# Four attention layers over 32 images: wider tiles, shift rows by query half, another bank for two layers' maxima, and a new order of steps

### What does this kernel compute?

```python
def layer0(x):                       # one head, width 128
    xn = group_norm(x, 8)
    q, k, v = xn @ Wq, xn @ Wk, xn @ Wv          # + biases
    return softmax(q @ k.T * 128**-0.5) @ v @ Wp + xn
def layer1(x):                       # eight heads, width 16
    h = group_norm(x, 32)
    q, k, v = split_heads(h @ wq, h @ wk, h @ wv)
    return softmax(q @ k.T * 16**-0.5) @ v @ wp + x
def layer2(x):                       # one head, width 128
    h = instance_norm(x)
    return x + softmax(q(h) @ k(h).T * 128**-0.5) @ v(h)
def layer3(x):                       # linear attention, q and k of width 16
    Qn, Kn = l2_norm(Q(x)), l2_norm(K(x))
    return gamma * (V.sum() + Qn @ (Kn @ V)) / (N + Qn @ (Kn.sum() + eps))
```

### What was edited?

- Products of 2, 16, 17 or 32 rows or columns on `P_CHAIN` are widened to 65 or 128 (zero padding, or rows whose result is set to zero), except for the sums of layers 0 and 2.
- The maxima of layers 0 and 2 are written to `P_HEAD`; one counter, `head_read`, counts the reads of that bank by the maxima and the heads' exponentials.
- The heads' maxima are taken in the order of the query halves; the shift row is built and sent four times per image instead of twice.
- The sums of layers 0 and 2 are inverted for each half straight from PSUM, and DMAs spread the reciprocals over 128 partitions into `fsum`; the gather, the copy on ScalarE and the spreading matmuls are gone.
- The order of all steps is a new table; the first four and last three images have tables of their own. Steps on GpSimd and VectorE that shared a name have places of their own.

```diff
+WIDE = HALF_C + 1
-PERIOD = 205.571
+PERIOD = 178.615
-MAX_READER = dict(m_max="m_max_read", f_max="f_max_read")
+MAX_READER = dict(m_max="m_max_read")
+HEAD_READER = dict(s_scores="s_exp", f_max="f_max_read")
...
+        def max_place(k):
+            g, h, a, t, kh = k // (4 * T), k // (2 * T) % 2, k // T % 2, k // 2 % (T // 2), k % 2
+            return 2 * g + a, T // 2 * h + t, kh
...
+        def times(i):
+            if i < len(EARLY):
+                return EARLY[i]
+            return LATE[i - images] if images - i <= len(LATE) else TIME
...
-            def m_row(b, g):
-                sp.wait_ge(sem.chain, chain_left("m_neg", b, g))
-                sp.dma_start(f32(qs[SHIFT_ROW::HEAD_ROWS, 2 * g:2 * g + 2, :]), f32(neg[:, g, :]))\
-                    .then_inc(sem.m_row, 16)
+            def m_row(b, r):
+                sp.wait_ge(sem.chain, chain_left("m_neg", b, r))
+                for a in range(2):
+                    row = 32 * (r % 2) + T * a
+                    sp.dma_start(f32(qs[SHIFT_ROW::HEAD_ROWS, 2 * (r // 2) + a, half(r % 2)]),
+                                 f32(neg[row:row + T, r // 2, :])).then_inc(sem.m_row[r], 16)
...
-                for part in range(2):
-                    row = FULL_ROW[layer] + part
-                    sp.dma_start(f32(zrow[row:row + 1, :]), f32(f_rz2[layer][:, part, :]))\
-                        .then_inc(f.row, 16)
+                sp.wait_ge(sem.chain, chain_left("f_recip", b, h, layer))
+                for j in range(4):
+                    part = slice(h * HALF + j * C, h * HALF + (j + 1) * C)
+                    row = f_rz[32 * j:32 * j + 1, h, :].rearrange("a (x n) -> a x n", x=1)
+                    sp.dma_start(fsum[:, part], row.broadcast_to([1, C, C])).then_inc(f.row[h], 16)
...
-                dve.reduce_max(f_mx[layer][:, v:v + 1], P_MAX[:, :], AX.X).then_inc(sem.max_read, 1)
+                dve.reduce_max(f_mx[layer][:, v:v + 1], P_HEAD[:, :], AX.X).then_inc(sem.head_read, 1)
...
-                dve.tensor_tensor(f_num[:, q], f_num[:, q], P_CHAIN[:, :], ALU.mult)\
-                   .then_inc(sem.chain, 1)
+                dve.tensor_tensor(f_num[:, q], f_num[:, q], fsum[:, q], ALU.mult)\
+                   .then_inc(f.div, 1)
...
-                max_free("f_max_read", b, v, layer)
+                head_free("f_max_read", b, v, layer)
                 for k in range(2):
-                    last = mm(P_MAX[:, half(k)], f_q[layer][0][:, tile(v)],
+                    last = mm(P_HEAD[:, half(k)], f_q[layer][0][:, tile(v)],
...
-                mm(P_CHAIN[0:G1 * T, 0:C], mx1[:, g, :], mat("neg_ident")).then_inc(sem.m_t, 1)
+                mm(P_CHAIN[0:WIDE, 0:C], mx1[:, r % 2, :], mat("ident")).then_inc(sem.m_t, 1)
...
-                if u == 0 and r % 2 == 0:
-                    pe.wait_ge(sem.m_row, b.at(PER.m_row, 16 * (r // 2 + 1)))
-                if r or u:
-                    pe.wait_ge(sem.s_p, b.at(PER.s_p, 2 * T * r + u))
+                if u == 0:
+                    pe.wait_ge(sem.m_row[r], b.at(PER.m_row, PER.m_row))
+                head_free("s_exp", b, r, u)
...
-                mm(P_CHAIN[:, :], spread_r[:, :], zrow[0:SPREAD, half(h)]).then_inc(sem.o_rb, 1)
+                mm(P_CHAIN[:, :], spread_r[:, :], zrow[:, half(h)]).then_inc(sem.o_rb, 1)
...
-            def f_spread(b, h, layer):
-                f, r = full(layer), slice(FULL_ROW[layer], FULL_ROW[layer] + 2)
-                if h == 0:
-                    pe.wait_ge(f.row, b.at(PER.f_row, 32))
-                chain_free("f_divide", b, h, layer)
-                mm(P_CHAIN[:, :], ones_r[r, :], zrow[r, half(h)]).then_inc(f.rb, 1)
...
-                    last = mm(P_CHAIN[0:D3 + 1, tile(t)], t_dn[:, 4 * h + t, :], mat("ident"))
+                    wide = slice((D3 + 1) * (4 * h + t), (D3 + 1) * (4 * h + t) + WIDE)
+                    last = mm(P_CHAIN[0:WIDE, tile(t)], t_dn_flat[:, wide], mat("ident"))
```

More of the change, by code:

```diff
@@ L174 @@
-    t_scale=[849.817],
-    t_turn=[862.257, 863.812],
-    t_turned=[850.439, 857.281],
-    t_out=[868.788, 872.209],
-    t_leave=[857.903, 865.989],
-    store=[910.151])
+    load=[0.01],
+    g_stat=[3.84],
+    g_average=[16.121],
+    g_var=[16.505],
+    g_apply=[20.309],
+    f_qk=[30.628, 532.795, 35.47, 535.718, 42.658, 538.432, 46.248, 541.244],
+    f_hi=[31.809, 533.976, 37.231, 536.899, 43.965, 539.613, 47.554, 542.424],
+    f_lo=[33.214, 535.381, 38.705, 538.304, 45.369, 541.018, 50.072, 543.829],
@@ new lines @@
+    f_value=[48.873, 543.743, 53.486, 547.26],
+    f_keep=[51.616, 544.963, 54.706, 548.48],
+    f_vlo=[53.783, 546.19, 57.498, 549.707],
+    f_max=[67.009, 544.727, 71.35, 552.178, 76.083, 554.243, 80.324, 563.938, 85.998, 571.848,
+        88.236, 575.943, 98.954, 578.161, 101.744, 580.404],
+    f_max_read=[68.08, 545.517, 72.264, 552.967, 76.877, 557.164, 81.348, 564.727, 86.96, 572.957,
+        89.274, 576.858, 99.993, 579.128, 102.658, 581.193],
+    f_shift=[84.804, 566.554, 104.211, 583.685],
@@ new lines @@
+    f_move=[141.838, 607.644, 175.277, 634.568],
+    f_sums=[136.155, 614.672, 170.099, 639.524],
+    f_recip=[137.406, 615.841, 172.372, 641.361],
+    f_return=[140.705, 616.741, 173.272, 642.261],
+    f_divide=[167, 621.07, 177.104, 646.272],
+    p_stat=[179.62],
+    p_average=[192.453],
+    p_var=[192.888],
+    p_apply=[195.149],
+    p_qk=[196.443, 198.943, 201.652, 205.517],
+    p_hi=[197.624, 200.124, 202.833, 206.698],
+    p_lo=[199.029, 201.529, 204.238, 208.102],
+    p_value=[253.809, 259.514],
@@ new lines @@
+    o_recip=[405.439, 500.899],
+    o_return=[406.269, 501.729],
+    o_move=[455, 495.374],
+    o_spread=[515.219, 520.521],
+    o_divide=[515.942, 521.439],
+    o_project=[516.905, 522.317],
+    o_residual=[519.718, 523.568],
+    i_stat=[526.745],
+    i_apply=[529.941],
+    f_out=[647.43],
+    t_project=[650.242, 655.187, 659.412],
+    t_tokens=[651.379, 656.324, 660.663],
+    t_norms=[661.344],
+    t_keys=[666.191],
+    t_matrix=[667.497],
+    t_keep=[669.61],
+    t_ksum=[674.403],
@@ L181 @@
+    t_scale=[675.145],
+    t_turn=[681.132, 703.133],
+    t_turned=[682.477, 704.352],
+    t_out=[683.604, 709.208],
+    t_leave=[684.936, 710.622],
+    store=[711.515],
+    g_root=[17.167],
+    p_root=[193.72],
+    i_root=[528.518],
+    t_root=[662.699],
+    g_scale=[19.394],
+    p_scale=[194.659],
+    i_scale=[529.486])
 CHAIN_READER = dict(g_average="g_var", p_average="p_var", f_qk="f_hi", p_qk="p_hi",
-                    f_value="f_keep", p_value="p_keep", m_turn="m_neg", f_sums="f_row",
@@ new lines @@
+LATE = [
+    dict(load=[-0.05],
+         g_stat=[3.78],
+         g_average=[16.06],
+         g_var=[16.45],
+         g_apply=[20.25],
+         f_qk=[30.57, 532.71, 35.41, 535.63, 42.6, 538.34, 46.19, 541.15],
+         f_hi=[31.75, 533.89, 37.17, 536.81, 43.91, 539.52, 47.5, 542.34],
+         f_lo=[33.16, 535.29, 38.65, 538.22, 45.31, 540.93, 50.01, 543.74],
+         f_value=[48.81, 543.65, 53.43, 547.17],
+         f_keep=[51.56, 544.87, 54.65, 548.39],
+         f_vlo=[53.72, 546.1, 57.44, 549.62],
+         f_max=[66.95, 544.64, 71.29, 554.51, 76.02, 560.46, 80.26, 562.78, 85.94, 564.98, 88.17, 567.25,
+         98.89, 577.41, 101.68, 580.07],
+         f_max_read=[68.02, 545.43, 72.2, 555.3, 76.82, 561.25, 81.29, 563.71, 86.9, 565.98, 89.21,
+         568.25, 99.93, 578.48, 102.59, 580.99],
+         f_shift=[84.74, 565.01, 104.15, 582.3],
+         f_base=[86.27, 566.67, 106.59, 585.52],
+         f_based=[88.03, 570.52, 107.94, 586.74],
+         f_scores=[93.82, 548.95, 98.19, 573.37, 101.11, 575.93, 104.88, 580.54, 106.95, 584.9, 111.08,
+         587.3, 116.03, 590.88, 120.06, 595.71, 126.76, 599.88, 136.32, 603.87, 144.65, 607.98, 147.12,
+         612.09, 149.56, 616.2, 154.85, 620.31, 157.35, 624.41, 162.53, 628.6],
+         f_less=[97.19, 572.35, 99.34, 574.39, 103.73, 577.89, 106.21, 582.12, 109.78, 586.15, 112.33,
+         588.47, 117.46, 592.13, 121.11, 596.97, 132.84, 600.91, 143.02, 605.02, 146.34, 609.13, 148.37,
+         613.23, 152.85, 617.34, 155.87, 621.45, 160.7, 625.62, 163.55, 629.75],
+         f_exp=[99.15, 573.32, 100.2, 575.29, 105.35, 578.6, 107.4, 582.84, 110.59, 587.52, 113.05,
+         589.82, 128.54, 592.85, 131.09, 598.16, 139.01, 602.27, 143.73, 606.38, 147.98, 610.49, 151.34,
+         614.6, 156.86, 618.71, 159.34, 622.82, 164.52, 626.93, 166.96, 631.12],
+         f_plo=[100.44, 574.6, 102.91, 577.75, 107.81, 581.07, 110.29, 585.3, 115.1, 589.98, 117.57,
+         591.22, 131, 595.31, 133.56, 600.62, 140.29, 603.56, 146.19, 608.85, 150.44, 612.95, 153.8,
+         617.06, 159.32, 621.17, 161.81, 625.28, 166.99, 629.39, 169.46, 633.58],
+         f_add=[-0.05, -0.05, 101.68, 576.51, 106.58, 579.83, 109.05, 584.06, 113.86, 588.74, 116.34,
+         592.45, 129.76, 594.07, 132.32, 599.38, -0.05, -0.05, 144.96, 607.61, 149.2, 611.72, 152.56,
```

(290 more changed lines are left out.)

748 lines of the change are left out of this document (530 added, 218 removed), and 188 rows, old and new, of tables (m_max, m_max_read, s_exp, s_scores).

### What did one profiled run look like?

The page is one execution under the profiler, slowest core; times in us unless marked ns, Lnnn a source line. Parts: engine busy times, 40 slices in busy tenths (PEclk is TensorE's granted clock), DMA queues, the critical chain, the costliest instruction groups (busy, mean ns, idle before and its releaser), DMA issues.

```text
span 6119.0 us, 81671 instructions
## 1 busy us (share of the span) xinstructions
PE 5733.8 (94%) x28818; PEld 2703.8 (44%) x28818; DVE 4583.2 (75%) x5748; ACT 4154.7 (68%) x5764; POOL 3432.1 (56%) x2739
## 2 busy tenths in 40 slices
PE   5789999999999999999999999999999999999885
PEld 2334444444444444444444444444444444444332
DVE  2677777877877778777777787777778777778642
ACT  2367777777777776777777777777777777777652
POOL 4336565556665655665555666555566655556333
PEclk7799999999999999999999999999999999999986
DMA  1011111011101101110101110110111011111100
GB/s 34 7 27 24 25 25 26 21 31 28 31 19 30 27 21 31 28 28 23 26 21 31 28 31 19 31 26 21 31 28 30 20 26 24 28 31 28 23 10 8
DMA packets 103479, 154.22 MB, mean 25 GB/s; under 512 B 63776, under 2 KB 66080, under 8 KB 102944
## 3 DMA queue, kind: packets, MB, share of 16 engines
q1 hardware_dynamic: 103072, 149.00, 10.9%
HBM read 18.13 MB, written 16.78 MB: 6 GB/s over the span
## 4 chain that ended last, share of the span: by engine, by line
PE 76%; DVE 15%; ACT 3%; issue 2%; POOL 1%; DMA 1%; SPq 1%; POOLq 0%; DVEq 0%; ACTq 0%
PE p_chain L1257 17%; PE p_max L1257 16%; PE p_sc L1257 12%; PE p_full L1257 11%; PE p_acc L1257 11%; PE p_head L1257 9%; DVE mx_half L1064 8%; DVE f2mx L1059 3%; ACT p L928 2%; DVE fp L1113 1%; DVE f0mx L1059 1%; ACT exact L835 0%; DVE x L1163 0%; POOL fsum L779 0%; DVE f_num L1131 0%
## 5 line engine op out<-in xcount | busy, mean ns | idle before, releaser
L1064 DVE TENSOR_REDUCE mx_half<-p_max 128x2 f32<-128x1024 f32 x2048 | 2508.6, 1225 | 882.7 <-PE p_max L1257 868.6
L928 ACT ACTIVATE p<-p_head 128x1024 f32<-128x1024 f32 x2048 | 2093.7, 1022 | 1001.0 <-PE p_head L1257 915.0
L758 POOL TENSOR_TENSOR fp_lo<-fp,fp_hi 128x512 fp32r<-128x512 f32 x1024 | 1319.8, 1290 | 866.7 <-ACT fp L892 866.5
L779 POOL TENSOR_TENSOR fsum<-fsum,fp 128x512 f32<-128x512 f32 x768 | 988.2, 1287 | 270.2 <-ACT fp L892 270.0
L1257 PE MATMUL p_acc<-p,v 128*17 128x512 f32 x8192 | 1080.0, 602 | 7.1 <-ACT p L928 7.0
L1257 PE MATMUL p_max<-ks,qs 63*128 63x512 f32 x4096 | 972.0, 471 | 79.5 <-DVE mx_half L1064 57.4
L1257 PE MATMUL p_head<-qs,ks 64*128 64x512 f32 x4096 | 966.0, 467 | 30.4 <-ACT p L928 17.9
L890 ACT ACTIVATE fp_hi<-fp 128x512 fp32r<-128x512 f32 x1024 | 642.8, 628 | 371.9 <-DVE fp L1113 293.6
L1257 PEld LDWEIGHTS p_max<-ks,qs 63*128 63x128 f32 x4096 | 386.8, 186 | 776.1 <-DVE mx_half L1064 614.4
L1257 PEld LDWEIGHTS p_head<-qs,ks 64*128 64x128 f32 x4096 | 385.9, 185 | 749.4 <-issue 412.2
L892 ACT ACTIVATE fp<-fp 128x512 f32<-128x512 f32 x1024 | 632.8, 618 | 0.0
(11 more groups left out here) (189 smaller groups left out, 8135.5 us busy)
## 6 DMA issues: line engine op xcount, KB each, us to landing
qs<-cq_hi SPq DMA_DIRECT2D x128, 256.0 KB, 4.7
ks<-ck_hi SPq DMA_DIRECT2D x128, 256.0 KB, 4.7
x_in<-x_dram SPq DMA_DIRECT2D x32, 512.0 KB, 3.4
qs<-cq_lo SPq DMA_DIRECT2D x64, 256.0 KB, 4.4
ks<-ck_lo SPq DMA_DIRECT2D x64, 256.0 KB, 5.1
out_dram<-x SPq DMA_DIRECT2D x32, 512.0 KB, 2.9
o<-o SPq DMA_DIRECT2D x256, 32.0 KB, 2.0
zrow<-rz SPq DMA_DIRECT2D x128, 16.0 KB
```

Of the source, the lines that this page charges most:

```text
L758: pool.tensor_tensor(fp_lo[u % 2][:, :], fp[u % 2][:, :], f32(fp_hi[u % 2][:, :]), ALU.subtract).then_inc(f.plo, 1)
L779: pool.tensor_tensor(dst, dst, fp[u % 2][:, :], ALU.add).then_inc(f.sum, 1)
L928: act.activation(p1[slot][:, 2 * pr:2 * pr + 2, :], P_HEAD[:, :].rearrange("p (e n) -> p e n", e=2), ACT.Exp, scale=float(DH) ** -0.5).the ...
L1064: dve.reduce_max(mx_half[:, pr, :, t, kh], P_MAX[:, :].rearrange("p (e n) -> p e n", e=2), AX.X)\
```

### How long did it take before?

| what | value |
|---|---|
| time, median of 3 runs | 6110.75 us (6108.04 to 6114.91) |
| profiled execution, span | 6119.0 us |
| TensorE (PE) busy | 5733.8 us, 94% |
| VectorE (DVE) busy | 4583.2 us, 75% |
| ScalarE (ACT) busy | 4154.7 us, 68% |
| GpSimd (POOL) busy | 3432.1 us, 56% |
| chain that ended last | PE 76%, DVE 15%, ACT 3%, issue 2% |

### What was expected?

TensorE was taken to bound the kernel where the change acts. Gains of 60 + 40 + 40 + 60 less 15 us added make 185 us, so 5,925 us, between 5,780 and 6,090; faster 0.85, the same 0.04, slower 0.11.

### Faster or slower?

Change in run time: +12.9%.

The changed kernel takes 6902.16 us (6899.41 to 6906.76, 4 runs) against 6112.82 us (6108.04 to 6114.91, 4 runs) before: a ratio of 1.129 (95% interval 1.1275 to 1.1307), 789 us slower. The forecast was 5,925 us.

The account below looks back on a forecast made before the run.

Parts of the forecast that it names:

- A DMA does that work now, off TensorE: Matmuls spreading the layers' reciprocals leave TensorE, 64.2 us busy and 35.1 us of waiting; counted as 60 us gained.
- small DMAs, 15 us at most: Cost added by the change: two short turns per image and small DMAs, 15 us at most.
- The ends: First and last images, with idle time and lower clocks, get orders of their own; worth perhaps 60 us.
- Waits in the middle: Layers 0 and 2 maxima leave the heads' maxima bank, scores wait for 16 steps instead of 32; 40 us gained.
- Wider products: Some ten narrow products per image become full, removing tile-shape changes at 0.11 us an edge; 40 us gained.
- The strongest counter-case: Scores' bank serves two readers in fixed order; a late exponential holds maxima and TensorE, 150 us more, ending at 6,180 us.
- The slower case: The whole kernel becomes slower instead of faster; chance 0.11.

### Why was the prediction wrong?

The prediction expected the change to take 185 us off; the kernel became 789 us slower. The main cause of the 789 us is the way in which the reciprocals of layers 0 and 2 reach the 128 partitions: by four transfers per half and layer, with a division behind them on VectorE, which works in order. With the division freed from that wait the kernel took 6292.1 instead of 6902.2 us, and with the transfers left out too 6115.8 us, against 6114.8 us for the kernel before on the same chip; both of these leave the softmax of layers 0 and 2 unnormalised. That is 786 of the 789 us. With the spread done by matmuls, and the rest of the change kept, the kernel computed everything in 6260.8 us: 641 us less than the changed kernel, but still 2.4% more than the kernel before. So the rest of the change gained nothing in sum.

The prediction's points in turn:

- *"A DMA does that work now, off TensorE"; a gain of 60 us, and "small DMAs, 15 us at most", which also held the two added turns of the heads' maxima.* This is the step that failed: what was put at 15 us at most cost 786 us. It counted the transfers as off the path because TensorE doesn't do them. But VectorE has to have their result: from the end of a reciprocal to the division that waits for the data took 10.3 to 11.1 us in the trace (in one case 4.0 us to issue four and some 6.4 us more), where the new order lists the division 3.8 to 4.3 us after the send in three of an image's four pairs of half and layer. The trace has 98 such waits in 32 images, 724 us. While VectorE stands no maxima are read, TensorE fills the two bank pairs and stops: the wait ahead of the heads' maxima products for VectorE to read their bank went from 57.4 to 476.8 us.
- *The clock.* In the 10 us behind a stop of 5.97 us TensorE's granted clock was 0.51, about the lower of its levels of 1.2 and 2.4 GHz, and over the middle of the run (2000 to 4000 us) it was 0.93 instead of 1.00; the prediction had no term for it. The middle holds 8780 of 29,330 matmuls, 9.58 of the 32 images: TensorE was busy 1768.93 / 9.58 = 184.7 us per image and idle 24.1 us. Without the transfers (9913 matmuls, 10.82 images) it was busy 1916.79 / 10.82 = 177.2 us and idle 7.7 us. Of the 23.9 us between them, two thirds are idle time and one third longer work.
- *The queue.* With the wait removed but the transfers kept, the load of the next image stood behind the transfers: its landing took 7.6 us instead of 3.5 us and VectorE waited 141.5 us for it. Leaving the transfers out as well took 176 us off; how much of that is the load alone was not separated. In the changed kernel the load is sent after the division and landed in 3.5 us, so this price shows only once the wait is gone: 610 and 176 us are a split by the order of removal. The prediction had no term for it.
- *The ends, a gain of 60 us from orders of their own for the first and last images.* Right in direction, too small: the span less 32 times the time of an image in the middle of the run fell from 346 us to 223 us, and to 6112.5 - 32 x 184.9 = 196 us without transfers (343, 233 and 215 us if an image's time is taken from the distance between the loads of successive images).
- *Waits in the middle, a gain of 40 us, since the layers' maxima leave the heads' maxima bank.* Wrong in sign. (It counted half of the middle's idle time as 75 us and halved it again; half of 58.6 us per 2,000 us is 85 us over the 32 images.) Even without the transfers, TensorE idled 147.8 us ahead of the heads' maxima products, against 79.5 us before, and an image of the middle took 184.9 us against 180.4 us (184.3 and 180.5 by that distance), with TensorE busy 2.1 us longer and idle 2.4 us longer. Thirty-two times 3.8 to 4.5 us is 122 to 144 us and consumes what the ends gave. Which of order, bank and shapes does this was not separated.
- *Wider products, a gain of 40 us.* The five groups that were widened and kept their count (the products with `tm`, `ka`, `t_dn`, `ma` and `spread_r`) took 254.7 us before and 248.0 us after: 7 us. The turns of the heads' maxima, twice as many, went from 25.4 to 52.9 us. What a saved change of shape gave the matmul behind it was not separated.
- *The strongest counter-case* was the scores' bank, which now serves two readers in one order, so that a late exponential would hold the maxima. With the layers' maxima put back into the heads' maxima bank the kernel took 7264.9 us, 363 us more (a single run, in which those products also stand slightly differently in the order), and with the shared bank kept and the transfers left out it was level with the kernel before; the bank was not the cause. The slower case was given 0.11 for the wrong reason.

A plain repair was tried and gave little: with the division and all that reads it listed 9 us later the wait fell from 724.0 to 76.5 us, but the time only to 6700.4 us. TensorE then waited elsewhere (131 us for layer scores to be read, 130 us at the bank of the short products); why the moved steps hold it there was not separated. So 724 us of wait can't be read as 724 us of gain; the kernels that take away the wait or the transfers size it.

### What carries over to other kernels?

Work that moves from a busy engine to a DMA is off the path only if the reader comes later than issue plus landing; count the issues one behind the other, and compare with the place that the order gives the reader. On an engine that works in order, one late reader holds every bank that the engine empties: look for the steps that are listed behind the reader, not only at the share of busy time. And ask which transfer stands next in the queue behind the new ones.

### What did the runs show of the hardware?

The spread transfers are slow for their size. The page of the changed kernel lists issues with KB each and the median time to landing:

```profile
fsum<-f_rz SPq DMA_DIRECT2D x512, 64.0 KB, 6.5
...
x_in<-x_dram SPq DMA_DIRECT2D x32, 512.0 KB, 3.5
...
out_dram<-x SPq DMA_DIRECT2D x32, 512.0 KB, 8.0
```

64 KB, a row of 512 bytes in one partition repeated for 128 partitions, took 6.5 us in the median (4.5 to 9.2), issued in fours, and 512 KB of a load 3.5 us. The kernel before also sent its reciprocals by transfers, but as single rows into `zrow`, whose transfers landed in 2.0 us (1.9 to 3.7), and left the copying over the partitions to matmuls. One issue took 0.60 us in the median, up to 2.2 us. The kernel's DMA packets went from 103,479 to 150,720; without these transfers they were 76,986.

The Trainium skill, in "DMA: Bandwidth & Descriptors", section "Anatomy of one DMA — SWDGE (gpsimd) path", fits a transfer's time as 2.0 us plus its bytes over 436 GB/s; worked out from that page, as an estimate, 64 KB would take 2.15 us. That fit is for GpSimd's path and these transfers were issued by SyncE; the trace has 6.5 us, and the measurement decides.

The Trainium skill, in "SBUF — State Buffer", section "Door 1: The DMA port swizzle", says that a DMA's bandwidth depends on how many of 16 ports its partitions reach, and by its mapping the four source partitions 0, 32, 64 and 96 reach two. At the 27.2 GB/s that follow from its figures for one port, an estimate for two 64 KB reads through one port is 4.8 us. No run here tested this: the sources were not moved to other partitions.
